# Causal attention and mixture-of-experts layer on one core: key blocks six ahead in half as many loads, small steps dealt over the block, near maxima behind both score halves

### Which function is being tuned?

```python
sa, ca, ga, sb, cb, gb = modulation(silu(c) @ wmod)           # per batch, rows of 256
h = layernorm(x) * (1 + ca) + sa                              # x: 4 x 2048 x 256
q, k, v = heads(h @ Wq + bq), heads(h @ Wk + bk), heads(h @ Wv + bv)   # 16 heads of 16
scores = einsum('bhid,bhjd->bhij', q, k)
rel = einsum('bhid,pd->bhip', q, rel_key)                     # 512 relative positions
bias = take_along_axis(rel, clip(j - i + 511, 0, 511))
attn = softmax(where(j <= i, (scores + bias) / 4, -inf))
x = x + ga * (merge(attn @ v) @ Wo + bo)
h = layernorm(x) * (1 + cb) + sb
x = x + gb * top2_of_8_experts(h)                             # three layers of 256 x 256 each
```

### What was edited?

Eight loads of 16 partitions per key block for the maxima (`kq`) become four of 32 partitions, with the matching order of rows in the queries: these are now loaded a second time into a new buffer `qf`, four loads per query block, and expanded by one GpSimd operation of 128 partitions with a new mask `mask_q` in place of two of 64 partitions. The mask is written in the modulation phase and goes through device memory to change its layout. Key blocks are loaded six ahead; at the start of attention two blocks of keys and one of values are loaded in place of twelve of both, with no wait ahead of them. In the plan, the five `turn` and `rows` steps are spread over up to 0.8 of a block, the token steps get other shares, and a new `gather` moves maxima in near pairs away from between the score halves, and small steps to a place's start or, in far pairs, to their end. Some buffers are shared to make room.

```diff
-WITHIN, ACROSS = range(5), range(5, 7)
+WITHIN, ACROSS = range(5), range(5, 6)
-QUADS, KQ_IN = 4, 8 * 16
+QUADS, KQ_IN, QE_IN = 4, 4 * 16, 8 * 16
...
+def quad_rows(sp, dst, src, done):
+    for row in range(0, P, 2 * D):
+        sp.dma_start(dst(row // 64)[row:row + 2 * D],
+                     src[row // (2 * D) % 2, 0:D].rearrange("d (v c) t -> (d v) (c t)", v=2)).then_inc(done, 16)
 def load_quads(sp, io, att, m):
-    for row in range(0, P, D):
-        u, v = row // (2 * D) % 2, row // D % 2
-        sp.dma_start(att.kq[row:row + D, m % RINGK].rearrange("d c t -> d (c t)"),
-                     io["s_k"][m, u, 0:D, QUADS * v:QUADS * (v + 1)].rearrange("d c t -> d (c t)")).then_inc(att.kq_in[m % RINGK], 16)
+    quad_rows(sp, lambda half: att.kq[:, m % RINGK].rearrange("r c t -> r (c t)"), io["s_k"][m], att.kq_in[m % RINGK])
 def load_groups(sp, io, att, n):
+    quad_rows(sp, lambda half: att.qf[:, n % 2, (1 - half) * HQ:(1 - half) * HQ + QUADS * P], io["s_q"][n], att.qe_in[n % 2])
...
-    half = part // 6
-    return pool.tensor_tensor(att.qq[64 * half:64 * half + 64, n % 2],
-                              att.qe[0:64, n % 2, :, half * HQ:(half + 1) * HQ].rearrange("p (a c) q -> p c a q", c=QUADS),
-                              mask.unsqueeze(3).broadcast_to([64, QUADS, H // QUADS, HQ]), ALU.mult)
+    return pool.tensor_tensor(att.qq[:, n % 2],
+                              att.qf[:, n % 2, HQ:].rearrange("p (c t) -> p c t", t=P)[:, :, 0:HQ].unsqueeze(2).broadcast_to([P, QUADS, H // QUADS, HQ]),
+                              keep["mask_q"][:, :].unsqueeze(1).unsqueeze(3).broadcast_to([P, QUADS, H // QUADS, HQ]), ALU.mult)
...
+                sp.wait_ge(pool_step, 1)
+                sp.dma_start(io["s_odd"].rearrange("(o p) a -> o (p a)", o=1), odd.rearrange("o e u d v a -> o (e u d v a)")).then_inc(odd_out, 16)
+                sp.wait_ge(odd_out, 16)
+                sp.dma_start(keep["mask_q"][:, :], io["s_odd"]).then_inc(odd_in, 16)
+                sp.wait_ge(odd_in, 16)
...
-                    for share, step, kind in ((0.15, 0.03, "norm"), (0.35, 0.1, "back"), (0.5, 0.17, "out"))]
+                    for share, step, kind in ((0.16, 0.03, "norm"), (0.32, 0.1, "back"), (0.48, 0.17, "out"))]
-            out += [(0.75, ("turn_h", n - 2))]
+            out += [(0.88, ("turn_h", n - 2))]
-            out += [(0.3, ("logit", (n - 3) // JT))]
+            out += [(0.64, ("logit", (n - 3) // JT))]
-            out += [(0.6, ("count", (n - 4) // JT))]
+            out += [(0.64, ("count", (n - 4) // JT))]
...
+    def gather(n, place, kind):
+        i, (j, part) = n % NB, divmod(place, 3)
+        if not 0 <= n < NBLK:
+            return place
+        if near(i, j):
+            return place + 1 if part == (0 if kind == 0 else 2) and place < 3 * i + 2 else place
+        return place if kind == 0 else 3 * j + 2
...
-        line += [((at + 0.7) / 5.5 * 0.45, 1, at, s) for at, s in enumerate(turning)]
+        over = max(0.3, min(0.8, 1 - 8 / total))
+        line += [((at + 0.5) / 5 * over, 1, at, s) for at, s in enumerate(turning)]
-        line += [(0.5 + 0.05 * at if n > 0 else 2 + at, 2, at, s) for at, s in enumerate(late)]
+        line += [(0.45 + 0.09 * at if n > 0 else 2 + at, 2, at, s) for at, s in enumerate(late)]
...
+            dealt.append((gather(n, place, kind), kind == 0 and 0 <= n < NBLK, kind, s))
+        plan[n] = []
+        for place, _, kind, s in sorted(dealt, key=lambda s: s[:2]):
...
-                        sp.wait_ge(m_in[1], 32)
-                        for j in range(4, NB):
+                        for j in range(4, LEAD):
                             load_kq(j)
+                        for j in range(4, LEAD - 1):
                             load_kv(0, j)
...
+                    if n < NBLK and i + LEAD < NB:
+                        load_kq(n + LEAD)
+                    if n + LEAD - 1 < NB:
+                        load_kv(0, n + LEAD - 1)
...
                     if i == NB - AHEAD and n + NB < NBLK:
-                        for j in range(AHEAD, NB):
+                        for j in range(AHEAD, LEAD):
                             load_kq((b + 1) * NB + j)
```

More of the change, by code:

```diff
@@ L105, in __init__ @@
         self.qy = a.sb("qy", [P, 2, HQ // G, H, G], F16)
+        self.qf = a.sb("qf", [P, 2, HQ + QUADS * P], F16)
         self.qq = a.sb("qq", [P, 2, QUADS, H // QUADS, HQ], F16)
@@ L180, in expand_groups @@
                                   ALU.mult)
-    mask = keep["mask_i"][0:64, :].unsqueeze(1)
-    if part == 5:
+    if part in ACROSS:
         return pool.tensor_tensor(att.qy[64:128, n % 2], att.qe[0:64, n % 2, :, HQ:P].rearrange("p h (g i) -> p g h i", i=G),
-                                  mask.unsqueeze(1).broadcast_to([64, HQ // G, H, G]), ALU.mult)
-    half = part // 6
-    return pool.tensor_tensor(att.qq[64 * half:64 * half + 64, n % 2],
-                              att.qe[0:64, n % 2, :, half * HQ:(half + 1) * HQ].rearrange("p (a c) q -> p c a q", c=QUADS),
-                              mask.unsqueeze(3).broadcast_to([64, QUADS, H // QUADS, HQ]), ALU.mult)
+                                  keep["mask_i"][0:64, :].unsqueeze(1).unsqueeze(1).broadcast_to([64, HQ // G, H, G]), ALU.mult)
+    return pool.tensor_tensor(att.qq[:, n % 2],
+                              att.qf[:, n % 2, HQ:].rearrange("p (c t) -> p c t", t=P)[:, :, 0:HQ].unsqueeze(2).broadcast_to([P, QUADS, H // QUADS, HQ]),
+                              keep["mask_q"][:, :].unsqueeze(1).unsqueeze(3).broadcast_to([P, QUADS, H // QUADS, HQ]), ALU.mult)
 def phase_modulation(nc, io, keep, prj, att):
@@ L207, in phase_modulation @@
         after = a.sb("after", [G, TABW], F16)
+        odd = a.sb("odd", [1, 2, 2, D, 2, QUADS], F16)
         tick = a.sb("tick", [P, B])
@@ L215, in phase_modulation @@
         rel_ready, table_out, table_in = a.sem("rel_ready"), a.sem("table_out"), a.sem("table_in")
+        odd_set, odd_out, odd_in = a.sem("odd_set"), a.sem("odd_out"), a.sem("odd_in")
         with nc.Block() as block:
@@ L260, in _ @@
                 pool.memset(keep["bound"][:, :], -LOWEST)
-                pool.memset(keep["iota8"][:, :], 0.0).then_inc(pool_step, 1)
+                pool.memset(keep["iota8"][:, :], 0.0)
+                pool.memset(odd[:, :, :, :, :, :], 0.0).then_inc(odd_set, 1)
+                pool.wait_ge(odd_set, 1)
+                for a4 in range(QUADS):
+                    last = pool.memset(odd[:, :, a4 // 2, :, a4 % 2, a4], 1.0)
+                last.then_inc(pool_step, 1)
                 pool.wait_ge(pool_step, 1)
@@ L388, in phase_project @@
         hf, hs = a.sb("hf", [P, 2, EH, CH]), a.sb("hs", [P, 2, 2, EH, CH], F16)
-        ws = a.sb("ws", [P, 3, 2, EH, E], F16)
+        ws = att.kq[:, 12:18].rearrange("p m c t -> p (m c t)").rearrange("p (w k e n) -> p w k e n", w=3, k=2, e=EH)
         qf = a.sb("qf", [P, 4, CH])
@@ L447, in _ @@
                         if parts[0] == 0:
-                            pool.wait_ge(att.qe_in[n], 64)
+                            pool.wait_ge(att.qe_in[n], QE_IN)
                         for part in parts:
@@ L634, in phase_attention @@
 def phase_attention(nc, io, keep, memory, first):
-    NPAIR, JT = 3, 4
+    NPAIR, JT, LEAD = 3, 4, 6
     KM = 3 * D
@@ L703, in phase_attention @@
         line = [((at + 0.5) / len(maxima) * end, 0, at, s) for at, s in enumerate(maxima)]
-        line += [((at + 0.7) / 5.5 * 0.45, 1, at, s) for at, s in enumerate(turning)]
+        over = max(0.3, min(0.8, 1 - 8 / total))
+        line += [((at + 0.5) / 5 * over, 1, at, s) for at, s in enumerate(turning)]
         line += [(share, 3, at, s) for at, (share, s) in enumerate(tokens)]
-        line += [(0.5 + 0.05 * at if n > 0 else 2 + at, 2, at, s) for at, s in enumerate(late)]
-        plan[n], numbers = [], ([], [], [])
+        line += [(0.45 + 0.09 * at if n > 0 else 2 + at, 2, at, s) for at, s in enumerate(late)]
+        dealt, numbers = [], ([], [], [])
         now, place = places[0], 0
@@ L713, in phase_attention @@
             now += step_time[s[0]]
-            sort = "max" if s[0] in ("near", "far") else "step"
+            dealt.append((gather(n, place, kind), kind == 0 and 0 <= n < NBLK, kind, s))
+        plan[n] = []
+        for place, _, kind, s in sorted(dealt, key=lambda s: s[:2]):
+            sort = "max" if kind == 0 else "step"
             number, behind = counted[sort], None
@@ L764, in phase_attention @@
         kq, qy, qq = first.kq, first.qy, first.qq
-        nought = a.sb("nought", [P, CH], F16)
+        nought = a.sb("nought", [P, P], F16)
         pt = a.sb("pt", [P, 2, H, P])
@@ L775, in phase_attention @@
         x = a.sb("x", [P, 4, E])
-        rs, at, aT = a.sb("rs", [P, H]), a.sb("at", [P, E]), a.sb("aT", [P, EH, P])
+        rs, at, aT = a.sb("rs", [P, H]), a.sb("at", [P, E]), on[:, 0:EH]
         stats, mv = a.sb("stats", [P, 6]), a.sb("mv", [P, 2])
@@ L785, in phase_attention @@
```

(13 more changed lines are left out.)

### What did one profiled run look like?

The page is one execution under the profiler, slowest core; times in us unless marked ns, Lnnn a source line. Parts: engine busy times, 40 slices in busy tenths (PEclk is TensorE's granted clock), DMA queues, the critical chain, the costliest instruction groups (busy, mean ns, idle before and its releaser), DMA issues. The chain is left out here.

```text
span 3653.8 us, 158317 instructions
## 1 busy us (share of the span) xinstructions
PE 3003.6 (82%) x70369; PEld 2451.4 (67%) x70369; DVE 2290.1 (63%) x3796; ACT 1460.8 (40%) x1765; POOL 1750.3 (48%) x1769
## 2 busy tenths in 40 slices
PE   6773599999969999998799999968999998489980
PEld 5442577777757777777677777757777777368770
DVE  6862467777346677763566777436677761465774
ACT  3540133444612344454133445522334455345551
POOL 5663654434457543444764434456544412212556
PEclk9886799999989999999799999988999999689995
DMA  4652111000131110013111101131110000544654
GB/s 125 183 155 61 45 36 35 31 20 28 48 95 45 39 40 22 27 37 87 57 42 36 36 20 31 37 103 44 31 33 29 28 12 16 173 137 145 195 174 147
DMA packets 259117, 245.23 MB, mean 67 GB/s; under 512 B 107928, under 2 KB 219388, under 8 KB 258316
## 3 DMA queue, kind: packets, MB, share of 16 engines
q1 hardware_dynamic: 237996, 193.67, 18.1%
q0 software_dynamic: 20448, 41.45, 3.7%
HBM read 150.44 MB, written 84.46 MB: 64 GB/s over the span
## 5 line engine op out<-in xcount | busy, mean ns | idle before, releaser
L1018 DVE TENSOR_TENSOR att_acc<-att_pair,att_acc 128x1024 f16<-128x1024 f32 x960 | 1165.5, 1222 | 386.7 <-PE att_pair L1163 205.8
L1105 ACT ACTIVATE att_pt<-att_pair 128x1024 f32<-128x1024 f32 x560 | 573.2, 1024 | 1418.6 <-PE att_pair L1145 1418.6
L1143 PE MATMUL att_pair<-att_qx,table_x 68*128 68x64 f16 x8960 | 733.8, 195 | 0.0
L1145 PE MATMUL att_pair<-att_qz,table_z 128*128 128x64 f16 x8960 | 730.9, 195 | 0.0
L177 POOL TENSOR_TENSOR att_qx<-att_qe,mask_i 64x1024 f16<-64x1024 f16 x128 | 239.3, 1887 | 871.5 <-PE att_po L1264 772.5
L1108 ACT ACTIVATE att_pt<-att_pair 128x1024 f32<-128x1024 f32 x528 | 514.3, 1026 | 318.7 <-PE att_pair L1183 314.9
L1145 PEld LDWEIGHTS att_pair<-att_qz,table_z 128*128 128x128 f16 x8960 | 626.8, 100 | 0.0
L1143 PEld LDWEIGHTS att_pair<-att_qx,table_x 68*128 68x128 f16 x8960 | 624.6, 99 | 0.0
L1264 PE MATMUL att_po<-att_pt,att_vn 128*17 128x128 f32 x17408 | 601.7, 280 | 7.5 <-ACT att_pt L1108 7.0
L1139 PE MATMUL att_pair<-att_qs,att_kn 113*128 113x64 f16 x8960 | 461.4, 196 | 142.9 <-issue 129.8
L1139 PEld LDWEIGHTS att_pair<-att_qs,att_kn 113*128 113x128 f16 x8960 | 352.4, 99 | 217.6 <-issue 191.5
(11 more groups left out here) (217 smaller groups left out, 4514.6 us busy)
## 6 DMA issues: line engine op xcount, KB each, us to landing
att_qe<-s_q SPq DMA_DIRECT2D x256, 128.0 KB
moe_xs<-s_h SPq DMA_DIRECT2D x78, 256.0 KB, 2.9
s_y<-moe_y SPq DMA_DIRECT2D x78, 256.0 KB, 2.9
s_v<-att_vn SPq DMA_DIRECT2D x32, 272.0 KB, 4.3
att_vn<-s_v SPq DMA_DIRECT2D x64, 136.0 KB, 2.3
s_q<-att_kq SPq DMA_DIRECT2D x64, 128.0 KB, 2.2
s_k<-att_kq SPq DMA_DIRECT2D x64, 128.0 KB, 2.4
att_qs<-s_q SPq DMA_DIRECT2D x128, 64.0 KB, 2.0
```

The lines of the kernel that those rows point to most:

```text
L1018: dve.tensor_tensor(held, got, held, ALU.max).then_inc(max_done, 1)
L1105: act.activation(pt[:, k % 2, :, t * 64:t * 64 + 64].rearrange("p h (x c) -> p x h c", x=2), full[:, :, :].rearrange("p x (h c) -> p x h c ...
L1143: pe.matmul(groups[:, :, g], keep["table_x"][:, y:y + P], qx[0:G * D + G, s, x * (XQ // G) + g], start=False, stop=False, skip_group_check ...
L1145: last = pe.matmul(groups[:, :, g], keep["table_z"][:, y:y + P], qz[:, s, x * (XQ // G) + g], start=False, stop=(g == XQ // G - 1), skip_g ...
```

### What were the times without the change?

| | before |
|---|---|
| Time, median of 3 runs (lowest to highest) | 3648.04 us (3644.26 to 3649.88) |
| The profiled execution: its own time / its span | 3655.8 us / 3653.8 us |
| Busy: TensorE / VectorE / ScalarE / GpSimd | 82% / 63% / 40% / 48% |
| Mean granted TensorE clock over the span, share of full speed | 0.916 |
| One maximum folded by VectorE, 128x1024 (L1018), mean | 1222 ns |
| TensorE busy in 340 to 380 us / 1060 to 1100 us / 1500 to 1600 us | 0.00 / 20.39 / 92.45 us |

### What was predicted before the run?

TensorE was taken as the limit in attention, busy over nine tenths of most slices. 3648 - 70 - 20 - 20 + 3 = 3541, predicted as 3540 us, between 3495 and 3582.

### What happened to the run time?

The edit saved 3.5% of the run time.

| | before | after |
|---|---|---|
| Median of 8 runs each, same chip | 3647.68 us | 3518.29 us (3508.92 to 3524.55) |
| Ratio, 95% interval | | 0.9647 (0.9632 to 0.9662) |
| The profiled execution: its own time / its span | 3655.8 / 3653.8 us | 3519.41 / 3517.4 us |
| Mean granted TensorE clock | 0.916 | 0.927 |

The account below looks back on a forecast made before the run.

Parts of the forecast that it names:

- The long gap: At attention's start, TensorE's 73.7 us gap while SyncE issues 156 loads ahead of GpSimd's queries; nearly all back, 70 us.
- The turns of batches: At three turns from one batch to the next, key loads delaying GpSimd's expansion: 7 us saved each, 20 us in all.
- The plan: In attention, spreading small steps shortens waits for their shared bank, though gathered steps meet; 20 us saved, both signs possible.
- The way to slower: In 280 near pairs, second maxima make TensorE wait half of 1.222 us: 171 us more, 3712 us; slower 0.04.
- The mask: At the start of attention, the mask's trip through memory may cost 3 us.

### Why was the prediction right, and in which term it was off?

The main cause of the measured gain of 129.4 us is that TensorE no longer stands still while SyncE issues key loads: its longest gap fell from 73.7 to 5.96 us, which alone made one query block 67.8 us shorter. Loading six ahead and halving the loads, with maxima and small steps still issued as before (the old plan), took 100.2 us off together (3539.3 against 3639.5 us). The new plan adds about 29 us, as the remainder of two opposite parts. Small steps are the transposes, projections and logits that share one PSUM bank.

- **The long gap is SyncE's queue, worth 70 us.** Right. The prediction held that 156 loads in a row, at 3.67 us for eight (72 us; in the trace they took 76.9), kept back the queries that GpSimd must expand before TensorE can go on. With six-ahead loading the gap of 73.7 us became 5.96 us and that query block 67.8 us shorter. Loading ahead alone shortened the block from 93.9 to 28.4 us; halving the loads alone, 108 in the queue, left a gap of 53.5 us. The wait that the change drops held SyncE for 20.8 us ahead of these loads; no run dropped it alone, and by the trace it could have taken at most that much off the gap, an estimate. Whatever follows a wait in SyncE's program order stands still with it: after the change SyncE issued nothing between 289.67 and 312.15 us, until a pair was over. The Trainium skill says on its page "DMA: Bandwidth & Descriptors", in the section "Anatomy of one DMA — SWDGE (gpsimd) path", that a DMA's semaphore wait happens on the issuing sequencer before dispatch. The section is about GpSimd's path; this trace agrees for SyncE, with that wait of 22.5 us.
- **The turns of batches, 20 us.** The sum came out by luck; its parts did not. The prediction took 7 us for each of three turns, half of the gap of 15.2 us that it read at the first, for SyncE's lateness behind 112 key loads (it reckoned 51 us for them, and they took 64.1). Against one GpSimd operation fewer, 1.89 us of an expansion that it put at 12 us and that takes 13.1, it set four more loads of queries per block, 1.8 us. The first five query blocks of the three later batches together became 22.7 us shorter. Loading six ahead alone gave 20.7 us there, which is the 7 us a turn. But with the loads halved too it was 42.2 us under the old plan, which the prediction had no term for, and the new plan took 19.5 us back; with nothing gathered the turns gained 38.2 us. Whether the halving helps there by fewer loads or by GpSimd's shorter expansion, no run holds apart. What stays, 5.6 us at the first turn, is GpSimd's own chain: expansion from 974.61, the row of maxima stored at 986.63, TensorE going on at 992.17.
- **The plan, 20 us "with both signs possible".** This is the term that was mis-sized: the net is about 29 us by medians, but it is a gain of 72 us by spreading the small steps (with new shares for the token steps) and a loss of about 42 us by gathering. That the net came near 20 us is luck. The five steps that reduce and turn a block's maxima share one bank with the output projection's steps; with them spread over up to 0.8 of a block and nothing gathered, the waits for that bank fall from 133 to 72 us. All the listed waits together fall by 41.5 us; TensorE's busy time falls by another 36.1 us, at a granted clock of 0.946 against 0.936, and why it does is not shown. Leaving out the gathering makes the kernel 3467.7 us, on a chip where the kernel before took 3639.5 us, and so faster than the change itself.
- **The way to slower: near maxima side by side make TensorE wait.** The prediction priced this at 171 us, half of VectorE's 1.222 us for each of 280 pairs. The sign was right and the size far too large: gathering the maxima alone cost 15 us, which is not clear of noise, gathering the small steps alone 20 us, and both 42 us. The mechanism was only half of it: it is one VectorE queue that serves maxima and small steps, and in the traces either kind in a row made the other wait longer.
- **The mask, 3 us.** No cost shows: attention's first matmul starts at 260.14 us where it started at 262.80 us. But this start lies between 258.99 and 264.29 us in the traces of the eight kernels, so 3 us could not be told from it.

Busy time would have misled here. TensorE's busy time fell by 70.8 us, from 3003.6 to 2932.8 us, with the very same 70369 matmuls. The Trainium skill, "Trainium Kernel Development and Optimization", "Performance Expectations", calls matmul busy time a bad metric for how close a kernel is to roofline (the chip's peak), because matmuls are pipelined. This trace agrees that busy time is no measure of the work, which did not change. Nor does a faster clock explain it: from the old plan to the change the busy time fell by 44.5 us although the clock fell too, from 0.936 to 0.927.

Open is how much of the loss by gathering is the clock's. The granted clock of the whole kernel was 0.926 to 0.932 in all executions of the change and 0.939 to 0.946 with nothing gathered. In the third query block of each of the three later batches it was 0.79, 0.79 and 0.75 in the changed kernel and 0.94 three times with nothing gathered, and the blocks took 32.8 to 34.1 and 30.0 to 30.2 us. Here are the windows of the first of these blocks in the changed kernel, then of two stretches in it, and the same with nothing gathered (engines' busy times in the order TensorE, its weight loads, VectorE, ScalarE, GpSimd, then clock, DMA share, GB/s):

```profile
1001.90:1034.70 32.80, 26.98 (x619) 23.75 (x616) 18.54 (x45) 6.26 (x7) 19.19 (x22) 0.79 0.16 47
...
1002.00:1008.00 6.00, 2.49 (x32) 1.51 (x28) 3.96 (x7) 1.02 (x1) 6.00 (x5) 0.92 0.34 93
1008.00:1020.00 12.00, 10.96 (x141) 9.92 (x141) 3.88 (x25) 1.02 (x1) 10.67 (x15) 0.50 0.22 72
```
```profile
994.80:1024.80 30.00, 23.59 (x621) 21.00 (x621) 17.73 (x45) 6.26 (x7) 19.00 (x22) 0.94 0.19 53
...
995.00:1001.00 6.00, 3.99 (x85) 3.50 (x86) 4.56 (x8) 1.02 (x1) 6.00 (x4) 1.00 0.30 77
1001.00:1007.00 6.00, 5.47 (x136) 4.88 (x136) 3.73 (x15) 1.02 (x1) 5.68 (x5) 1.00 0.46 126
```

In this stretch the waits come first. In the changed kernel five small steps follow each other with no score matmul between them, TensorE waits 1.6, 0.8, 0.8 and 0.9 us for VectorE ahead of four of them, and it is busy for 2.49 of 6 us; then the granted clock stands at 0.50, the lower of its two levels (1.2 GHz), for the 12 us that follow. With nothing gathered the same steps have score matmuls between them, TensorE is busy for 3.99 of 6 us, and the clock stays at 1.00 (2.4 GHz). No run held the clock apart from the waits, so how the loss of 42 us divides between them is not settled.

### What carries over to other kernels?

Count the loads that stand in one queue ahead of the one load that the next stage hangs on: 156 small loads at 0.46 us were a gap of 73.7 us, and loading a few blocks ahead, with the wait ahead of them dropped, took 65.5 us off the query block that it stood in without moving fewer bytes. Where two kinds of work share one slower engine, deal both out evenly; gathering both kinds in one place cost about 42 us here, and a change that bundles a spread (72 us) with a gathering (minus 42 us) is worth taking apart. Where small steps that each wait for another engine stand in a row, look at TensorE's granted clock behind them too.

### What did the runs show of the hardware?

Eight loads of 16 KB each took SyncE 3.67 us to issue and four of 32 KB took 1.82 us, so at these sizes the issue cost goes by the load and not by its bytes: 0.46 us in both. Where 112 loads of 16 KB were issued behind each other in the last-but-one block of a batch before, they took 0.57 us each; what slowed them there was not tried.

```profile
932.76 64.12 SPq L136 DMA_DIRECT2D att_kq<-s_k  x112
```

TensorE's granted clock fell to 0.50 (1.2 GHz) at the end of a stretch of 6 us in which it was busy for 2.49 us with 32 matmuls, and stood there for 12 us in which it was busy for 10.96 us. The four matmuls of the output projection took 2.07 us there, and 1.10 us with nothing gathered, where the clock was 1.00:

```profile
1008.52 2.07 PE L1257 MATMUL att_pk<-att_wog,att_on 128*128 128x256 f32 x4 [0.85 <-DVE att_on L1071]
```
